# A fused attention kernel on eight cores: query and key projections in three single-pass products, their weights through the inverse area, and an addition of the second attention moved behind four key stackings

## The chip, the cores and the metric

The kernel runs on the 8 cores of one Trainium2 chip, as one launch. Each core has five engines with a row of instructions each: PE (matrix products), DVE (VectorE), ACT (ScalarE), POOL (GpSimd) and SP, which here only issues transfers. They wait for each other through semaphores. The metric is the device time of the slowest core in microseconds (us), as a median over runs; less is better. The matrix engine's clock has two levels, 1.2 and 2.4 GHz; the profile's granted clock of 1.00 is the higher.

## The reference, cut to what matters

Two transformer layers on x of 4 x 1024 x 128. The part that the change touches most is the attention of the first layer:

```python
q = einsum('btd,od->bto', x, wq)        # 16 heads of 64; the same for k, v
q, k = apply_rotary_emb(q), apply_rotary_emb(k)
scores = einsum('bhid,bhjd->bhij', q, k) * 64 ** -0.5   # causal
out = einsum('bhij,bhjd->bhid', softmax(scores), v)
out = einsum('btd,od->bto', out, wo)

x = x + layernorm(attention_0(layernorm(x)))
x = x + layernorm(silu_ffn(layernorm(x)))               # hidden 384
x = x + layernorm(attention_1(layernorm(x)))            # 16 heads of 8, biases, all 1024 keys
x = x + layernorm(encoder_with_moe(layernorm(x)))       # 4 x 1024 rows, 8 experts, top 2
```

All of it is float32, and the result has to agree with that closely.

## The kernel before, in words

Every core computes the whole first layer by itself; from the second attention on, each core keeps only its own 128 rows of each batch for the queries, and all 1024 rows for keys and values. So no core waits for another, and the eight run the same program.

**The first attention** goes over 4 batches by 8 head pairs, so 32 pairs (`ALL`), two heads of 64 to a pair, in the 128 partitions. For one pair `g`:

- `project(g, j)` (L478): four products of 128 x 128 weights with 512 tokens, j = 0, 1 for the two halves of the queries, 2, 3 for the keys. Weights `w0` and tokens `xT` are float32. The result goes into one of two banks (`bank[j % 2]`, tile `ms`).
- DVE turns them (rope), in `turn`: a product with the cosines and sines (`extra<-ms,area`, 128x1024), a shuffle, an addition into `qs` or `ks` (`area<-extra`).
- Queries and keys are split into a high and a low part in the format fp32r, which PE multiplies in one pass: ACT copies the high parts (`high_part`, `high_differences`), DVE and POOL subtract to get the low ones (`query_low_parts`, L1509 `ops<-area,ops`; `key_low_parts`). Scores are then three products, high x high, high x low, low x high.
- To have a maximum ahead of the exponentials, PE computes the high scores of the pair in nine `max_visit`s (L504, L512), and DVE reduces each visit (L1599). The maxima are turned on PE, negated on ACT (`minus_maxima`, which signals `rows_ready`), stored, and loaded again as two rows (`max_rows`, L357). PE adds them to the scores as a fourth product, ones times maxima (`st<-ops,ones_row`, L547), which waits for `rows0_loaded`.
- ACT takes exponentials, PE weighs the values (`weigh`, L573), POOL adds the exponentials up by keys (`add_keys`, L1385 to L1392, in ranges of columns), PE sums the partitions (`sum_keys`), and ACT copies the four sums out (`drain_sums` into `sums`).
- SP brings the sums into rows (`sums_to_rows`), DVE takes reciprocals, and SP stores these and loads them again, spread over 64 partitions per head (`spread_inverses`, L369 and L374: `area<-inverse`, 2 x 256 KB) into `inv`. DVE multiplies the pair's output by `inv` (`scale_out`, signal `scaled`), in one of 11 slots of `outT` (`SLOTS`).
- When the 8 pairs of a batch are through, `project_out` gives the output in two halves; it stands at the end of the pairs g % 8 = 1 and 2 of the next batch. ACT drains each half, DVE takes its statistics, POOL its inverse roots, ACT normalises it, and POOL adds it to x (`add_out`), one pair after another.

The pairs overlap: in the stretch of pair g, PE has the scores of g, the maximum visits of g+1 and g+2, the key projections of g+2 in its steps (`project(g + 2, KEYS_IN_STEP[kt])`), and the two query projections of g+3 at its end. All rows are written out by hand for each engine, in the order in which the engine goes through them. SP has one such row as well, and all its loads go through one queue.

**The weights before.** `load_wqk0(g + 3)` (L343) brings 128 KB of query and key weights into `w0[:, 0:2]`, after the rope of pair g+2 is through; `load_wv0` (L347) the value weights, 64 KB, into `w0[:, 2]`. In SP's row for pair g stand, in this order: `sums_to_rows(g-1)`, `load_wqk0(g+3)`, `spread_inverses(g-1)`, `load_wv0(g+2)`, `max_rows(g+1)`.

**The second attention** stacks 16 small heads into groups. ACT and DVE split keys and queries, POOL stacks keys (`stack_keys`, L1464, `parts<-parts,area`, two halves of 512 for each of four groups), DVE stacks the queries of the first batch (L336, `parts<-extra,area`), and PE takes maxima (L842) and scores (L862). At the joint, POOL first adds the ffn's last output to x (`add_down(B - 1)`, L1435, `x_all<-x_all,y`) and then stacks the first keys. While the second attention runs, DVE normalises the tokens of the batches to come (`tokens`, L1534).

## Time and profile before

| What | us |
|---|---|
| median of 3 runs | 1507.15 |
| lowest and highest run | 1506.81, 1531.26 |
| profiled execution, its own time | 1507.26 |
| its span (slowest core, 6) | 1505.5 |
| PE busy | 1339.8 (89%) |
| DVE busy | 1062.9 (71%) |
| POOL busy | 941.1 (63%) |
| ACT busy | 721.9 (48%) |

The span is the time from the first to the last instruction on the core; the profiled execution's own time is 1.8 us longer, for what lies around it. Busy times are sums of what the profiler recorded for instructions of one engine. The ends of matrix products are modelled, so PE's busy time says less than the times at which products start. A row of the timeline gives the start, the length, engine, line, operation, the tile written and the tiles read, then sizes; in brackets stands how long the engine was idle ahead of it, and what released it. The first attention takes some two thirds of the span, 32 pairs one after another, the second attention follows from about 1160 us on.

### The profile page before, as it was taken

The numbers are of one execution on the slowest core, as the hardware profiler recorded it, in microseconds if no ns is written. First come the engines' busy times: TensorE is split into PE (matmuls) and PEld (weight loads), VectorE is DVE, ScalarE is ACT, GpSimd is POOL, SyncE is SP. The second block draws the span as 40 slices with busy tenths as digits, with TensorE's granted clock in tenths as the row PEclk, the third lists the DMA queues.
The fourth block names the chain that finished last, engine by engine and source line by source line (L and its number), as shares of the span: only waits on it lengthen the run. The fifth ranks groups of instructions, "written<-read, shape, count | busy, mean of one in ns | idle before, by whom it ended". The sixth has DMA issues, their size and how long they took to land. (4 is left out here: it accounts for less than half of the span.)

```text
span 1505.5 us, 27866 instructions; the slowest of 8 cores (1501.9 to 1505.5 us)
## 1 busy us (share of the span) xinstructions
PE 1339.8 (89%) x10568; PEld 789.3 (52%) x10568; DVE 1062.9 (71%) x1779; ACT 721.9 (48%) x1095; POOL 941.1 (63%) x734
## 2 busy tenths in 40 slices
PE   3599999999999999999999999999997569996396
PEld 1255555555665555565555566555475245553164
DVE  4778888888779888778988867985346565662523
ACT  1044545454445554445654444555556456664032
POOL 1168888888779888777988767998543333320000
PEclk9599999999999999999999999999999679997598
DMA  4000110001000001000011000011131000000000
GB/s 114 6 7 21 35 27 21 21 25 37 21 22 21 21 26 36 21 22 21 21 25 37 21 21 22 21 24 46 29 103 55 0 1 2 2 1 2 0 1 8
DMA packets 19973, 36.38 MB, mean 24 GB/s; under 512 B 3904, under 2 KB 13824, under 8 KB 19456
## 3 DMA queue, kind: packets, MB, share of 16 engines
q1 hardware_dynamic: 19840, 34.59, 8.2%
q8 instruction: 85, 1.39, 0.4%
q14 instruction: 48, 0.39, 0.1%
HBM read 33.50 MB, written 0.52 MB: 23 GB/s over the span
## 5 line engine op out<-in xcount | busy, mean ns | idle before, releaser
L1392 POOL TENSOR_TENSOR area<-area 128x640 f32<-128x640 f32 (+5 forms) x256 | 338.8, 1350 | 2.9 <-ACT area L1088 2.7
L1599 DVE TENSOR_REDUCE mxs<-ms 128x2 f32<-128x1024 f32 (+3 forms) x283 | 237.2, 866 | 75.8 <-PE ms L512 70.4
L547 PE MATMUL st<-ops 64*128 64x512 f32 (+3 forms) x2304 | 276.3, 357 | 13.5 <-ACT area L1088 9.8
L1088 ACT ACTIVATE area<-st 128x1024 f32<-128x1024 f32 (+3 forms) x256 | 197.7, 805 | 186.0 <-PE st L547 103.0
L547 PEld LDWEIGHTS st<-ops 64*128 64x128 f32 x2304 | 195.9, 185 | 137.5 <-issue 109.7
L1509 DVE TENSOR_TENSOR extra<-ms,area 128x1024 f32<-128x1024 f32 x128 | 153.8, 1222 | 71.3 <-PE ms L483 70.9
L573 PE MATMUL av<-area 128*64 128x512 f32 (+3 forms) x1024 | 196.9, 498 | 0.0
L1392 POOL TENSOR_TENSOR area<-area,p_more 128x768 f32<-128x768 f32 (+3 forms) x128 | 175.9, 1394 | 1.7 <-ACT p_more L1088 1.6
L1344 POOL TENSOR_TENSOR rstd<-var,neghalf 128x4 f32<-128x4 f32 (+3 forms) x29 | 33.7, 1163 | 197.3 <-DVE var L1526 184.4
L1008 ACT ACTIVATE ops<-area 128x1024 fp32r<-128x1024 f32 x96 | 101.5, 1057 | 107.1 <-DVE area L1509 77.3
L1599 DVE TENSOR_REDUCE mxs<-st 128x2 f32<-128x1024 f32 (+2 forms) x101 | 121.2, 1205 | 39.1 <-PE st L504 22.7
L483 PE MATMUL ms<-xT,w 128*128 128x512 f32 x256 | 141.0, 657 | 3.7 <-ACT xT L1008 1.7
L1088 ACT ACTIVATE p_more<-st 128x1024 f32<-128x1024 f32 (+2 forms) x128 | 98.8, 805 | 86.1 <-PE st L547 47.6
L504 PE MATMUL ms<-ops 64*128 64x512 f32 (+1 forms) x566 | 111.0, 406 | 14.8 <-ACT area L1008 5.8
L1509 DVE TENSOR_TENSOR area<-extra 128x512 f32<-128x512 f32 x128 | 113.8, 892 | 4.2
L1841 DVE TENSOR_REDUCE mxs<-ms 128x1 f32<-128x512 f32 x128 | 85.3, 688 | 43.7 <-PE ms L842 43.4
L1008 ACT ACTIVATE area<-ms 128x512 f32<-128x512 f32 (+1 forms) x99 | 58.9, 596 | 111.3 <-PE ms L587 77.9
L573 PE MATMUL av<-p_more,area 128*64 128x512 f32 (+3 forms) x512 | 100.2, 498 | 0.0
L1464 POOL TENSOR_TENSOR parts<-parts,area 128x512 fp32r<-128x512 f32 x32 | 40.6, 1277 | 89.4 <-ACT area L1227 89.1
L842 PE MATMUL ms<-parts 128*128 128x512 f32 x128 | 64.6, 530 | 33.0 <-POOL parts L1464 15.7
L1563 DVE STREAM_SHUFFLE extra<-extra 128x512 f32<-128x512 f32 x128 | 94.0, 737 | 0.0
L573 PEld LDWEIGHTS av<-area 128*64 128x64 f32 x1024 | 60.6, 136 | 51.1 <-issue 34.9
(202 smaller groups left out, 2353.7 us busy)
## 6 DMA issues: line engine op xcount, KB each, us to landing
area<-inverse SPq DMA_DIRECT2D x64, 256.0 KB, 3.9
area<-wmoe SPq DMA_DIRECT2D x8, 514.0 KB, 13.2
w<-wl SPq DMA_DIRECT2D x32, 128.0 KB, 2.4
w<-wl SPq DMA_DIRECT2D x32, 64.0 KB, 1.9
rows<-area SPq DMA_DIRECT2D x128, 2.0 KB
area<-late SPq DMA_DIRECT2D x1, 1622.5 KB, 9.3
x_all<-x_in SPq DMA_DIRECT2D x1, 1536.0 KB, 15.2
area<-rope SPq DMA_DIRECT2D x1, 1024.0 KB, 11.8
```

What stands on the lines that cost most here:

```text
L483: nc.tensor.matmul(take(j % 2), w0[:, kind, :], xT[:, batch_of(g) % 2, c * CH:(c + 1) * CH], start=True, stop=True).then_inc(full_dve, 1)
L504: last[h] = nc.tensor.matmul(to[:, h, off:off + width], QH[u][r, i * P:(i + 1) * P], KH[g % 2][r, c * CH:c * CH + width], start=True, stop ...
L547: last[h] = nc.tensor.matmul(st_pair[c][:, h, a - c * CH:CH], k[r], q[r, a:z], start=(kt == 0 and n == 0), stop=(n == len(products) - 1), ...
L573: mm = nc.tensor.matmul(av[h * C0:(h + 1) * C0, a:z], v0[:, g % 2, kt, h * C0:(h + 1) * C0], p0[(TILES * g + kt) % SPARE][:, h, a:z], star ...
L842: nc.tensor.matmul(next_bank((m_free, 2 * H1 * b + j + 1)), queries1[:, b, n, g, :], keys1[:, b % 2, n, c * CH:(c + 1) * CH], start=True, ...
L1008: return nc.scalar.activation(dst, src, ACT.Copy)
L1088: nc.scalar.activation(p0[(TILES * g + kt) % SPARE][:, :, a:z], st_pair[c][:, :, a - c * CH:CH], ACT.Exp, scale=SCALE0).then_inc(exps, 1)
L1392: done = nc.gpsimd.tensor_tensor(total[:, cols], total[:, cols], this[:, cols], ALU.add)
L1509: return nc.vector.tensor_tensor(dst, a, b, op)
L1563: nc.vector.stream_shuffle(turned[:, j % 2, 1], turned[:, j % 2, 1], SWAP).then_inc(dve_own, own.up())
L1599: last = nc.vector.tensor_reduce(columns[:, c if i >= 4 else 2, :, i], source[:, :, off:off + width], AX.X, ALU.max)
L1841: nc.vector.tensor_reduce(mx[:, c, column:column + 1], source, AX.X, ALU.max).then_inc(m_free, 1)
```

## The change

**Projections.** A query or key projection is now three fp32r products, as the scores are: high weights x high tokens, high weights x low tokens, low weights x high tokens. ACT copies the high weights (`high_weights`, 128x256), DVE subtracts to get the low ones (`low_weights`), into a tile `halves`; the tokens are split the same way once per batch (`high_tokens`, `low_tokens`, 128x1024).

**Where the weights lie.** The raw weights are loaded into the second half of `inv`, the area of the spread inverses, and the sums of keys go into its first half. So the load of the weights of pair g+3 waits until `inv` has been used (`scaled`) instead of the rope, and `spread_inverses` waits for the low weights (`wl_ready`). The order of SP's row stays.

**The output projection** of a batch, and all that follows from it, stands one pair earlier (g % 8 = 0 and 1), and `outT` has 10 slots instead of 11.

**The second attention.** POOL's addition of the last ffn output goes behind the first four key stackings; its inverse roots stay in place. DVE takes the moments of the tokens of two later batches in steps of their own ahead of the normalisation, instead of together with it.

```diff
-SLOTS = PAIRS + 3
+SLOTS = PAIRS + 2
...
-        w0 = sb("w0", [P, 3, P])
+        w0 = sb("w0", [P, P])
...
+            halves = first.enter_context(nc.sbuf_tensor("halves", [P, 4, P], F32R))
+            XL = first.enter_context(nc.sbuf_tensor("tokens_low", [P, T], F32R))
...
+        XH, WH, WL = ops0[:, 13, :], halves[:, 0:2], halves[:, 2:4]
...
-        sums = cut(13312, CH)
+        sums, raw_weights = inv[:, 0:CH], inv[:, CH:CH + 2 * P]
...
             def load_wqk0(g):
-                sp.dma_start(w0[:, 0:2].rearrange("p k c -> p (k c)"), wl0[g % PAIRS][:, 0:2 * P]).then_inc(
+                if g > 0:
+                    sp.wait_ge(wl_ready, g)
+                if g > 4:
+                    sp.wait_ge(scaled, g - 4)
+                sp.dma_start(raw_weights, wl0[g % PAIRS][:, 0:2 * P]).then_inc(
                     wqk0_loaded, DMAS)
...
                 if g > 0:
                     sp.wait_ge(scaled, g)
+                sp.wait_ge(wl_ready, min(g + 5, ALL))
                 sp.wait_ge(inv_stored, DMAS * (g + 1))
...
                 if g + 3 < ALL:
-                    sp.wait_ge(rope_done, 2 * CHUNKS * (g + 3))
                     load_wqk0(g + 3)
...
-                    pe.wait_ge(wqk0_loaded, DMAS * (g + 1))
-                    pe.wait_ge(xT_ready, 2 * (batch_of(g) + 1))
-                nc.tensor.matmul(take(j % 2), w0[:, kind, :], xT[:, batch_of(g) % 2, c * CH:(c + 1) * CH],
-                                 start=True, stop=True).then_inc(full_dve, 1)
+                    pe.wait_ge(wl_ready, g + 1)
+                    pe.wait_ge(xl_ready, batch_of(g) + 1)
+                to, cols = take(j % 2), slice(c * CH, (c + 1) * CH)
+                for n, (w, x) in enumerate(((WH, XH), (WH, XL), (WL, XH))):
+                    mm = nc.tensor.matmul(to, w[:, kind, :], x[:, cols], start=(n == 0), stop=(n == 2))
+                mm.then_inc(full_dve, 1)
...
-                if g > PAIRS and g % PAIRS in (1, 2):
-                    project_out(batch_of(g) - 1, g % PAIRS - 1)
+                if g >= PAIRS and g % PAIRS in (0, 1):
+                    project_out(batch_of(g) - 1, g % PAIRS)
...
+            def high_weights(g):
+                act.wait_ge(wqk0_loaded, DMAS * (g + 1))
+                if g > 0:
+                    act.wait_ge(rope_done, 2 * CHUNKS * g)
+                copy(WH.rearrange("p k c -> p (k c)"), raw_weights).then_inc(wh_ready, 1)
...
             def drain_sums(g):
                 act.wait_ge(full_act, full.next())
                 if g > 0:
-                    act.wait_ge(sums_loaded, 4 * DMAS * g)
+                    act.wait_ge(scaled, g)
...
+                    if (kt, c) == (4, 1) and g + 3 < ALL:
+                        high_weights(g + 3)
+                    if (kt, c) == (4, 1) and g % PAIRS == PAIRS - 3 and batch_of(g) + 1 < B:
+                        high_tokens(batch_of(g) + 1)
...
-            add_down(B - 1)
+            roots_and_shifts(TILES)
...
                 if front:
                     stack_keys(b + 1, 1)
+                    if b < 0:
+                        add_down(B - 1, known=True)
...
+            def low_weights(g):
+                dve.wait_ge(wh_ready, g + 1)
+                low, high_part = (w.rearrange("p k c -> p (k c)") for w in (WL, WH))
+                tt(low, raw_weights, high_part.bitcast(F32), ALU.subtract).then_inc(wl_ready, 1)
...
                 if g + 2 < ALL:
                     query_low_parts(g + 2)
+                if g + 3 < ALL:
+                    low_weights(g + 3)
+                if g % PAIRS == PAIRS - 3 and batch_of(g) + 1 < B:
+                    low_tokens(batch_of(g) + 1)
...
+            def tokens_moments(n):
+                dve.wait_ge(ffn_added, n % B + 1)
+                moments(TILES, lambda i: x_all[:, n % B * TILES + i, :])
...
-                    if 0 <= b < B - 3 and s == OUTPUTS1_AT:
+                    if 0 <= b < B - 3 and s == OUTPUTS1_AT or b < 0 and s == STEPS1 - 2:
+                        tokens_moments(B + b + 3)
+                    if 0 <= b < B - 3 and s == OUTPUTS1_AT + 2:
                         tokens(B + b + 3)
```

How the rows of instructions move is shown at three places. Line numbers in rows of the changed kernel are its own.

SP, one pair of the first attention, before: the weights (`w<-wl`, 128x256), the store of the reciprocals, the two loads of spread inverses, the value weights and the two rows of maxima.

```order
L343 DMA w<-wl 128x256 [waits rope_done]
L369 DMA inverse<-rows 16x128 [waits inv_ready]
L374 DMA area<-inverse 64x1024 [waits inv_stored,scaled]
L374 DMA area<-inverse 64x1024
L347 DMA w<-wl 128x128 [waits values_ready]
L357 DMA ops<-mrows 1x8x128 [waits rows_ready]
L357 DMA ops<-mrows 1x8x128
```

The same place of the changed kernel:

```order
L356 DMA area<-wl 128x256 [waits scaled,wl_ready]
L382 DMA inverse<-rows 16x128 [waits inv_ready]
L388 DMA area<-inverse 64x1024 [waits inv_stored,wl_ready,scaled]
L388 DMA area<-inverse 64x1024
L360 DMA w<-wl 128x128 [waits values_ready]
L370 DMA ops<-mrows 1x8x128 [waits rows_ready]
L370 DMA ops<-mrows 1x8x128
```

The order is the same; the first load waits for other things, and the first load of inverses waits for `wl_ready` too, which DVE gives.

DVE, the second half of a pair, before: the joining of the maxima, the first visit of the next pair but one (`mxs<-st`), the low part of the queries (`ops<-area,ops`), four visits, and the scaling of the output (`area<-area`).

```order
L1605 TENSOR_REDUCE mxs<-mxs 128x2x4 [waits max_free]
L1599 TENSOR_REDUCE mxs<-st 128x2 [waits max_full1,max_full0,rows_ready]
L1509 TENSOR_TENSOR ops<-area,ops 128x1024 [waits hi_done]
L1599 TENSOR_REDUCE mxs<-st 128x2 [waits max_full1,max_full0]
L1599 TENSOR_REDUCE mxs<-ms 128x2 [waits max_full1,max_full0]
L1599 TENSOR_REDUCE mxs<-st 128x2 [waits max_full1,max_full0]
L1599 TENSOR_REDUCE mxs<-ms 128x2 [waits max_full1,max_full0]
L1509 TENSOR_TENSOR area<-area 128x1024 [waits av_free,inv_loaded]
```

The same place of the changed kernel:

```order
L1648 TENSOR_REDUCE mxs<-mxs 128x2x4 [waits max_free]
L1642 TENSOR_REDUCE mxs<-st 128x2 [waits max_full1,max_full0,rows_ready]
L1543 TENSOR_TENSOR ops<-area,ops 128x1024 [waits hi_done]
L1543 TENSOR_TENSOR halves<-area,halves 128x256 [waits wh_ready]
L1642 TENSOR_REDUCE mxs<-st 128x2 [waits max_full1,max_full0]
L1642 TENSOR_REDUCE mxs<-ms 128x2 [waits max_full1,max_full0]
L1642 TENSOR_REDUCE mxs<-st 128x2 [waits max_full1,max_full0]
L1642 TENSOR_REDUCE mxs<-ms 128x2 [waits max_full1,max_full0]
L1543 TENSOR_TENSOR area<-area 128x1024 [waits av_free,inv_loaded]
```

One instruction has come in, the subtraction that gives the low weights, between the low part of the queries and the second visit.

POOL, the joint to the second attention, before: the inverse roots of the last ffn output, its addition to x, eight stackings of keys, and roots of the second attention's tokens.

```order
L1344 TENSOR_TENSOR rstd<-var,neghalf 128x8 [waits var_ready]
L1349 TENSOR_TENSOR var<-mv,rstd 128x8 [waits rstd_ready]
L1435 TENSOR_TENSOR x_all<-x_all,y 128x1024 [waits down_read]
L1464 TENSOR_TENSOR parts<-parts,area 128x512 [waits k_split] x8
L1344 TENSOR_TENSOR rstd<-var,neghalf 128x2 [waits var_ready]
```

The same place of the changed kernel:

```order
L1375 TENSOR_TENSOR rstd<-var,neghalf 128x8 [waits var_ready]
L1380 TENSOR_TENSOR var<-mv,rstd 128x8 [waits rstd_ready]
L1496 TENSOR_TENSOR parts<-parts,area 128x512 [waits k_split] x4
L1467 TENSOR_TENSOR x_all<-x_all,y 128x1024 [waits down_read]
L1496 TENSOR_TENSOR parts<-parts,area 128x512 [waits k_split] x4
L1375 TENSOR_TENSOR rstd<-var,neghalf 128x2 [waits var_ready]
```

The addition has moved behind the first four stackings.

## Rows read from the trace of the kernel before

**Rows 1.** Windows, one pair: us, busy time (and count) by engine, granted clock, DMA.

```profile
571.15:601.30 30.15, 29.38 (x249) 16.39 (x247) 25.31 (x33) 15.04 (x22) 25.46 (x20) 1.00 0.11 27
```

**Rows 2.** Timeline of PE in that pair: projections, a visit, the product with the maxima.

```profile
573.20 1.98 PE L483 MATMUL ms<-xT,w 128*128 128x512 f32 x4
...
576.87 0.50 PE L504 MATMUL ms<-ops 64*128 64x512 f32 x2 [0.16 <-DVE extra L1509]
...
580.46 1.12 PE L483 MATMUL ms<-xT,w 128*128 128x512 f32 x2
...
601.19 0.42 PE L547 MATMUL st<-ops,ones_row 64*128 64x512 f32 x2
```

**Rows 3.** Timeline of DVE in that pair.

```profile
574.37 2.36 DVE L1509 TENSOR_TENSOR extra<-ms,area 128x1024 f32<-128x1024 f32 x2 [1.50 <-PE ms L483]
...
577.49 0.69 DVE L1509 TENSOR_TENSOR area<-extra 128x512 f32<-128x512 f32 x1
...
585.03 1.48 DVE L1509 TENSOR_TENSOR area<-extra 128x512 f32<-128x512 f32 x1
...
594.56 1.28 DVE L1509 TENSOR_TENSOR ops<-area,ops 128x1024 fp32r<-128x1024 f32 x1
596.64 1.23 DVE L1599 TENSOR_REDUCE mxs<-st 128x2 f32<-128x1024 f32 x1 [0.80 <-PE st L512]
```

**Rows 4.** Timeline of POOL in that pair: two additions of `add_keys`.

```profile
583.87 2.09 POOL L1386 TENSOR_TENSOR area<-p_more,area 128x896 f32<-128x896 f32 x1
...
594.70 2.28 POOL L1392 TENSOR_TENSOR area<-area 128x512 f32<-128x512 f32 x1
```

**Rows 5.** Timeline of PE in the second attention: score products in fp32r.

```profile
1304.22 0.70 PE L862 MATMUL st<-parts 128*128 128x512 f32 x2
...
1307.13 0.62 PE L862 MATMUL st<-parts 128*128 128x512 f32 x2
```

**Rows 6.** By line: duration in ns, min/median/max, first and last start, form.

```profile
L862 PE MATMUL st<-parts x128: 387/397/799, 1217.7 to 1379.2; 128*128 128x512 f32 x128
...
L483 PEld LDWEIGHTS ms<-xT,w x256: 186/189/337, 19.7 to 1005.3; 128*128 128x128 f32 x128
```

**Rows 7.** Timelines of DVE and POOL in the second attention: normalisations and stackings.

```profile
1221.61 8.34 DVE L1534 TENSOR_SCALAR area<-x_all,mv,rstd 128x128 f32<-128x128 f32 x8 [1.75 <-POOL rstd L1344]
...
1234.26 2.14 DVE L1534 TENSOR_SCALAR area<-x_all,mv,rstd 128x128 f32<-128x128 f32 x8 [1.76 <-POOL rstd L1344]
...
1221.87 5.30 POOL L336 TENSOR_TENSOR parts<-extra,area 32x512 fp32r<-32x512 f32 x4 [0.30 <-POOL rstd L1344]
```

**Rows 8.** Timeline of SP's queue in the pair of rows 1: issues and their length.

```profile
593.27 1.14 SPq L374 DMA_DIRECT2D area<-inverse  x2
596.52 0.34 SPq L347 DMA_DIRECT2D w<-wl  x1
596.91 1.40 SPq L357 DMA_DIRECT2D ops<-mrows  x2
```

**Rows 9.** The page's loads: count, KB each, median us from issue to landing.

```profile
area<-inverse SPq DMA_DIRECT2D x64, 256.0 KB, 3.9
...
w<-wl SPq DMA_DIRECT2D x32, 64.0 KB, 1.9
```

**Rows 10.** The DMA view, 0 to 10 us: the value weights of the first pair.

```profile
w<-wl SPq DMA_DIRECT2D x1, 64.0 KB, 9.0
```

**Rows 11.** Timeline of ACT at the start: a copy into fp32r.

```profile
31.89 1.06 ACT L1008 ACTIVATE ops<-area 128x1024 fp32r<-128x1024 f32 x1 [3.66 <-DVE area L1509]
```

**Rows 12.** Timelines of DVE, POOL and PE at and behind the joint to the second attention.

```profile
1163.34 2.82 DVE L336 TENSOR_TENSOR parts<-extra,area 32x512 fp32r<-32x512 f32 x4 [2.05 <-ACT extra L1241]
...
1171.89 2.34 POOL L1435 TENSOR_TENSOR x_all<-x_all,y 128x1024 f32<-128x1024 f32 x1 [8.58 <-ACT y L1054]
...
1176.77 1.19 PE L842 MATMUL ms<-parts 128*128 128x512 f32 x2 [15.70 <-POOL parts L1464]
...
1237.05 0.79 PE L842 MATMUL ms<-parts 128*128 128x512 f32 x1 [5.13 <-DVE mxs L1841]
```

More of the change, by code:

```diff
@@ L194, in block_program @@
         extra = sb("extra", [P, 4 * CH])
-        area = sb("area", [P, 13824 + SLOTS * T])
+        area = sb("area", [P, 13824 + SLOTS * T + T])
         def cut(a, n):
@@ L595, in project_out @@
                 if b < B - 1:
[L597 to L598 removed]
+                    pe.wait_ge(av_free, 2 * (PAIRS * (b + 1) + half) + 1)
+                    pe.wait_ge(rows_ready, PAIRS * (b + 1) + half + 2)
                     to = half1[0]
@@ L1044, in drain_x, with high_tokens @@
                         xT_ready if (b, half) != (B, 1) else turned_done, 1)
+            def high_tokens(b):
+                act.wait_ge(xT_ready, 2 * (b + 1))
+                copy(XH, xT[:, b % 2]).then_inc(xh_ready, 1)
             def drain_out(b, half):
@@ L1124, in _ @@
             values(0)
+            high_weights(1)
             minus_maxima(0)
@@ L1414, in _ @@
             for g in range(ALL):
-                if g > PAIRS and g % PAIRS in (4, 5):
-                    add_out(batch_of(g) - 1, g % PAIRS - 4)
+                if g > PAIRS and g % PAIRS in (3, 4):
+                    add_out(batch_of(g) - 1, g % PAIRS - 3)
                 for kt in range(1, TILES):
@@ L1425, in _ @@
                     key_low_parts(g + 2)
-                if g > PAIRS and g % PAIRS in (2, 3):
+                if g > PAIRS and g % PAIRS in (1, 2):
                     roots_and_shifts(4)
@@ L1429, in _, with add_down @@
                     roots_and_shifts(TILES)
-            def add_down(b):
-                roots_and_shifts(TILES)
+            def add_down(b, known=False):
+                if not known:
+                    roots_and_shifts(TILES)
                 pool.wait_ge(down_read, b + 1)
@@ L1662, in _ @@
             for g in range(ALL - 1):
-                half_out = g > PAIRS and g % PAIRS in (2, 3)
+                half_out = g > PAIRS and g % PAIRS in (1, 2)
                 next_tokens = g % PAIRS == PAIRS - 4 and batch_of(g) + 1 < B or g == ALL - 2
```

46 lines of the change are left out of this document (27 added, 19 removed).

## The prediction

> **What bounds the kernel now.** I read the page's list of engines first, then windows of single pairs of the first attention, then the timelines of one pair engine by engine, and at last the joint to the second attention. The page has PE ahead of all other engines. The windows view shows one pair as 30.15 us at granted clock 1.00, the full level of 2.4 GHz, with PE busy 29.38, DVE 25.31, ACT 15.04 and POOL 25.46 [rows 1]. So PE looks like the bound, and less PE work looks like time. But the busy time of PE is a modelled one, so the reader should look at who fetches what from whom inside the pair.
>
> Call T the start of a pair's two projections that end it, 573.20 [rows 2]. DVE takes up the first of them at 574.37, 1.17 after T, and multiplies both until 576.73 [rows 3]. Only then is the two-bank space free, and PE's visit stands at 576.87 with an idle 0.16 in front of it: DVE decides. DVE's shuffle, addition and reduction of that visit are what PE's column sums wait for, and from those GpSimd starts its additions; the one at 583.87 lasts until 585.96 [rows 4]. DVE's rope addition that comes at 585.03 takes 1.48 us, of which 0.55 lie behind 585.96, where its like at 577.49, with GpSimd idle, took 0.69 [rows 3]: with two inputs in SBUF it stood until GpSimd's instruction was over. The next product and so PE's next visit hang on that. From T to the last of the four products the pair is therefore a ring of DVE, POOL and PE; from there to the next T it is PE's own row of work, with no projection in it.
>
> **The change part by part.** (1) The matmuls. A full-precision projection of 512 columns is two records, and two projections take 1.98 [rows 2]. The new form is three single-pass records on the same 128 rows. The nearest rows are the second attention's score products, 128x128 on 512 columns in this number format: two in 0.62, or 0.70 behind another format [rows 5], each lasting 0.39 at the least [rows 6]. So the spacing is 0.62 - 0.39 = 0.23 and the first takes 0.70 - 0.39 = 0.31. The double projection becomes 0.31 + 4 x 0.23 + 0.39 = 1.62 instead of 1.98, each of the two single ones 0.31 + 0.23 + 0.39 = 0.93 instead of 1.12 [rows 2]. On PE that is 0.36 + 2 x 0.19 = 0.74 per pair, some 24 us over 32 pairs; with the idle 0.16 it is the upper bound of the gain, and nothing is the lower.
> What counts is when DVE gets its first operand: 0.93 plus the 0.05 by which DVE follows (1.17 less the 1.12 of one projection), 0.98 after T, or 1.00 with some doubt, instead of 1.17. The ring after it (two products, shuffle, addition, reduction, column sums, GpSimd's two copies and additions, the blocked rope addition) has the lengths it had: the single projections are done earlier, but DVE's addition at 585.03 stands before the same GpSimd instruction anyway. So I take 0.17 per pair, some 5 us in all.
>
> (2) The weights. ScalarE, busy half the pair [rows 1], copies 256 columns, which I cost at nothing: its idle time hides them, and if they were late the subtraction below would be, by as much. DVE gets a subtraction of 256 columns behind the low part of the queries (594.56, 1.28 us for 1024 columns), so about 0.3 us of its own by those columns, and behind it DVE sits idle for 0.80 [rows 3]. That cover would hide it. But the subtraction, too, has two inputs in SBUF, and GpSimd has an instruction standing since 594.70 that gets its turn when the query's one ends at 595.84, and runs until 596.98 [rows 4]. Where VectorE and GpSimd met on several instructions in a row they took turns: eight normalisations, 2.14 us when GpSimd leaves them alone, took 8.34 while GpSimd had four additions of 5.30 in the same stretch [rows 7]. So I let GpSimd go first, and the subtraction ends at 596.98 + 0.28 = 597.26; without that, at 596.15. DVE's reduction then starts at 597.26 instead of 596.64; PE asks for it two visits later, so I count the 0.6 as hidden, and 0.6 a pair if it is not.
> On the Trainium skill (SBUF — State Buffer, section "Who interferes with whom"): a VectorE instruction with two SBUF inputs and a GpSimd instruction that reads SBUF exclude each other for a whole instruction. The rows just named agree with it (1.48 against 0.55); by that rule it is the later end, 597.26, as well.
>
> (3) The queue, which the change does not name. The raw weights now lie inside the area of the inverse sums, so SP holds the load of the inverses until the subtraction of the pair is done, and behind it in SP's row stand the value weights and the two rows of maxima that PE needs for its product with the ones vector. Before: inverses issued at 593.27, value weights 596.52, maxima 596.91 to 598.31 [rows 8]. PE takes the maxima at 601.19 and does not wait [rows 2]. Now: inverses at about 597.3 (the earlier case: 596.2), two issues of 0.57, weights 0.39, maxima 1.40. The inverses land 3.9 after their issue [rows 9], the second so at 597.3 + 0.57 + 3.9 = 601.8. The maxima are issued last at 599.5; if they went past the inverses, with the 1.9 of the small weight load [rows 9] they would land at 601.4, 0.2 late. If they queue behind 512 KB of inverses, they land some 0.3 to 0.6 after those, about 602.3: 1.1 late. At the kernel's start the 64 KB load, issued behind larger ones, took 9.0 us [rows 10] instead of its 1.9, so I let loads of one queue keep their order and take 1.1 (both ends: 0 and 1.5). That wait stands on PE's own row from 601.19 to T, nothing absorbs it: DVE waits 1.50 for PE there already [rows 3].
> Per pair: -0.17 + 1.1 = +0.95, in the 28 pairs (1 to 28) that both spread inverses and split weights: +26.6.
>
> (4) Special pairs. Three pairs split the next batch's tokens: ScalarE 1.06 for 1024 columns [rows 11], DVE 1.28 and another GpSimd turn. Part of it lies under the wait of (3); +1 each. Six pairs take half an output's statistics behind the subtraction: no more than +0.5 each, and I count none. The output projection stands one pair earlier and now needs the last pair's scaling at once: with the inverses there at 601.8 and up to 2 for the multiplication that ends near 603.8, and PE comes to it behind the next pair's two projections, at 573.20 + 30.15 + 2 = 605.4. Nothing. Together +3.
>
> (5) The start. Before the first projection stand the tokens' copy, 1.06 [rows 11], their subtraction, 1.28 as in [rows 3], and weights of some 0.3: 2.6, of which the shorter projection gives back some 0.6. +2.
>
> (6) The second attention. PE waits 15.70 for GpSimd's first stacked keys, which stand behind an addition at 1171.89 that itself waited 8.58 for ScalarE [rows 12]. Now four stackings come first. The first chunk's keys are split before ScalarE turns to the queries; VectorE stacks queries from 1163.34 [rows 12] with the same pair of ports, so its four turns (2.82) and three of GpSimd's at 1.32, a quarter of the 5.30 in [rows 7], give 1170.1 as PE's start instead of 1176.77: -6.7. The bounds are the addition alone, -2.3, and the addition with its wait, 2.34 + 8.58, -10.9. Later DVE holds PE up for 5.13 with two normalisations of tokens [rows 12]; their moments now lie ahead, in stretches where DVE waits. I take the 5.13 as saved, 2 to 8 as bounds. Together -12.
>
> The profiled execution took 1507.26 us, 0.11 over the median of 1507.15. The sum: 1507.3 + 26.6 + 3 + 2 - 12 = 1526.9; I say 1527.
>
> **The rivals.** *The maxima are in time* (VectorE's subtraction goes before GpSimd's instruction, or loads pass each other). For it: by 596.2 + 5 = 601.2 the queue's delay would just fit; against it the taking of turns. Then 28 x 0.17 is 5 us gained: 1507.3 - 5 + 3 + 2 - 12 = 1495. This is the side opposite to mine: the point from which it decides is a subtraction that ends before 596.2.
> *PE's saving carries through*: if DVE's addition at 585.03 slips past GpSimd's instruction (0.69 instead of 1.48) and the maxima are in time, the whole 0.74 + 0.16 per pair could go: 1507.3 - 32 x 0.9 + 3 + 2 - 12 = 1472. Against it: GpSimd starts from the same column sums as the ring, so the two meet as before.
> *A longer wait*: the inverses collide with the other cores' loads or the half-output pairs add theirs, 1.7 a pair: 1507.3 + 28 x 1.53 + 3 + 2 - 12 = 1543.
> *The passes do not follow each other closely.* If every single-pass record had to wait out its own weight load, 0.19 by the median row [rows 6], the first product would come two loads, some 0.4, later than counted, and the ring with it: 1527 + 28 x 0.4 = 1538. The products of [rows 5] carry such loads and stand 0.23 apart, so little speaks for it. The Trainium skill (TensorE: Matmul & The Clock Gate, section "The mechanism") says that a weight load overlaps a running matmul only where the row groups differ, which would make this the rule for full-height projections; [rows 5] disagree with it.
>
> **How the numbers follow.** Forecast 0.55 (its own range 1516 to 1538), maxima in time 0.28, longer wait 0.10, saving carried through 0.05, exposed weight loads 0.02. The range takes in the first two and most of the third: 1486 to 1545. The bound of 2 per cent, about what a measurement of this kernel can tell from no change, is 1477 and 1537. Faster by more: the fourth case, 0.05. Slower by more: the longer wait, half of the exposed loads and a little of the forecast's upper edge, 0.10 + 0.01 + 0.03 = 0.14. Within: 0.81.
>
> **What would show it.** In the profile after: records of a projection 0.23 apart; the pair's first product 0.98 to 1.00 after T; the subtraction of 256 columns lasting over 1 us where it meets GpSimd; inverses issued 3 to 4 us later than before; PE idle ahead of the product with the ones vector, by DMA; a pair of 31.1 us; PE's first maximum of the second attention 6 to 10 us earlier relative to the ffn. The prediction is wrong if pairs take 30.0 or less, and wrong in its queue step if PE does not wait for the maxima.

## The result and the profile after

The changed kernel takes 1559.29 us (median of 4 runs, 1557.6 to 1563.06) where the kernel before takes 1507.14: a ratio of 1.0346, interval 1.0331 to 1.0361. It is slower by 52 us, on the side that was forecast but above the range. The profiled execution took 1563.06 us, with a span of 1561.2 on core 3. The cores now differ. This is the view of the cores, span and mean granted clock:

```profile
core 0: 1540.6 us, clock 0.951
...
core 3: 1561.2 us, clock 0.940
```

Cores 0, 2, 4 and 6 end at 1541 to 1547, cores 1, 3, 5 and 7 at 1555 to 1561; before, all eight lay between 1501.9 and 1505.5. Line numbers are those of the kernel that a row belongs to. One plain pair on core 3 in the timeline of PE, the answer to [rows 2]:

```profile
166.53 0.50 PE L560 MATMUL st<-ops,ones_row 64*128 64x512 f32 x2 [1.77 <-DMA ops<-mrows]
168.09 0.63 PE L560 MATMUL st<-ops,ones_row 64*128 64x512 f32 x2
170.31 0.50 PE L496 MATMUL ms<-ops,halves 128*128 128x512 f32 x1
170.65 0.39 PE L496 MATMUL ms<-tokens_low,halves 128*128 128x512 f32 x1
170.88 0.62 PE L496 MATMUL ms<-ops,halves 128*128 128x512 f32 x2
...
199.68 0.50 PE L560 MATMUL st<-ops,ones_row 64*128 64x512 f32 x2 [1.35 <-DMA ops<-mrows]
```

PE now idles 1.77 and 1.35 us ahead of the product with the ones vector, and a transfer ends the wait, the rows of maxima. Before, it did not wait there. DVE, POOL and SP in the same pair, the answers to [rows 3], [rows 4] and [rows 8]:

```profile
171.31 2.36 DVE L1543 TENSOR_TENSOR extra<-ms,area 128x1024 f32<-128x1024 f32 x2 [4.12 <-PE ms L496]
...
181.82 1.64 DVE L1543 TENSOR_TENSOR area<-extra 128x512 f32<-128x512 f32 x1
...
192.70 1.50 DVE L1543 TENSOR_TENSOR halves<-area,halves 128x256 fp32r<-128x256 f32 x1
...
186.88 7.04 POOL L1423 TENSOR_TENSOR area<-area 128x640 f32<-128x640 f32 x4
```

```profile
188.54 0.34 SPq L382 DMA_DIRECT2D inverse<-rows  x1
194.27 1.57 SPq L388 DMA_DIRECT2D area<-inverse  x2
195.88 0.56 SPq L360 DMA_DIRECT2D w<-wl  x1
196.49 1.40 SPq L370 DMA_DIRECT2D ops<-mrows  x2
```

The chain can be read off: the store of the reciprocals is issued at 188.54; the loads of the inverses, which wait for this store and for the low weights, are issued at 194.27, just behind the end of the subtraction of the low weights (192.70 + 1.50 = 194.20). From T (170.31) the issue comes at 23.96, against 20.07 before. The subtraction itself ends 0.28 behind GpSimd's additions (186.88 + 7.04 = 193.92). The rows of maxima follow 2.2 later; the second load of inverses lands at 199.09, and PE gets the maxima at 199.68.

Behind the wait something stands that no part of the prediction had. The windows view of core 3 (busy times of PE, PEld, DVE, ACT and POOL, then the granted clock), first three single stretches of a microsecond, then two pairs, the answer to [rows 1]:

```profile
165.00:166.00 1.00, 0.00 (x0) 0.00 (x0) 0.30 (x2) 0.82 (x1) 1.00 (x2) 1.00 0.08 15
167.00:168.00 1.00, 1.00 (x8) 0.82 (x6) 0.19 (x1) 0.86 (x1) 1.00 (x3) 0.50 0.00 0
171.00:172.00 1.00, 1.00 (x7) 0.54 (x5) 0.69 (x1) 0.03 (x1) 0.00 (x0) 1.00 0.00 0
...
166.50:199.70 33.20, 30.70 (x251) 17.79 (x251) 26.94 (x34) 15.69 (x22) 25.18 (x20) 0.95 0.08 24
199.70:231.60 31.90, 29.09 (x249) 16.94 (x249) 28.61 (x49) 15.58 (x22) 25.85 (x20) 1.00 0.09 25
```

PE was idle from 165, and behind that its granted clock is 0.50, the lower level of 1.2 GHz; by 171 it is back. A pair with such a spell takes 33.2 us, one without 31.9, where a pair before took 30.15. Summed over the 32 pairs, core 3 waits 33.4 us ahead of that product and runs 49.0 us at the lower level, core 0 22.1 and 18.0; before, both are nothing but for 0.9.

The second attention, the answer to [rows 12]:

```profile
1232.11 5.86 DVE L345 TENSOR_TENSOR parts<-extra,area 32x512 fp32r<-32x512 f32 x4 [1.71 <-ACT extra L1272]
...
1232.81 4.60 POOL L1496 TENSOR_TENSOR parts<-parts,area 128x512 fp32r<-128x512 f32 x3
...
1238.02 1.22 PE L855 MATMUL ms<-parts 128*128 128x512 f32 x2 [8.20 <-DVE parts L345]
...
1240.67 2.36 POOL L1467 TENSOR_TENSOR x_all<-x_all,y 128x1024 f32<-128x1024 f32 x1 [1.52 <-ACT y L1077]
```

PE waits 8.20 instead of 15.70, now for VectorE's queries, which take turns with GpSimd's key stackings (5.86 us instead of 2.82), and the addition comes behind PE's start. From the last pair's first product with the ones vector to the end of the span, the cores take 445.7 to 448.4 us, where before they took 458.7 to 462.3.

### The profile page after: what moved, and what is told of

Same layout as the page of the kernel before. It is cut to its first block and busy times, and to the rows that moved or that the text cites. A ratio compares the mean times of both kernels' runs of the same rounds, so it can differ in the third digit from the quotient of the medians.

```text
span 1561.2 us, 28253 instructions; the slowest of 8 cores (1540.6 to 1561.2 us)
## 1 busy us (share of the span) xinstructions
PE 1349.9 (86%) x10696; PEld 821.9 (53%) x10696; DVE 1142.5 (73%) x1815; ACT 742.5 (48%) x1131; POOL 943.9 (60%) x734
## 5 line engine op out<-in xcount | busy, mean ns | idle before, releaser
L1423 POOL TENSOR_TENSOR area<-area 128x640 f32<-128x640 f32 (+5 forms) x256 | 335.4, 1337 | 2.7 <-ACT area L1111 2.5
L560 PE MATMUL st<-ops 64*128 64x512 f32 (+3 forms) x2304 | 283.3, 364 | 7.7 <-ACT area L1111 5.7
L586 PE MATMUL av<-area 128*64 128x512 f32 (+3 forms) x1024 | 201.4, 508 | 0.0
L1375 POOL TENSOR_TENSOR rstd<-var,neghalf 128x4 f32<-128x4 f32 (+3 forms) x29 | 42.4, 1463 | 188.4 <-DVE var L1560 175.1
L1543 DVE TENSOR_TENSOR area<-extra 128x512 f32<-128x512 f32 x128 | 118.1, 925 | 4.5 <-DVE extra L1597 0.5
L496 PE MATMUL ms<-ops,halves 128*128 128x512 f32 x256 | 111.4, 457 | 6.2 <-DVE halves L1543 6.2
L1416 POOL COPY area<-area 128x128 f32<-128x128 f32 x42 | 12.6, 300 | 167.0 <-ACT area L1021 155.2
L496 PEld LDWEIGHTS ms<-ops,halves 128*128 128x128 f32 x256 | 51.5, 201 | 73.2 <-issue 30.6
```

Source lines behind the costliest of these rows:

```text
L496: mm = nc.tensor.matmul(to, w[:, kind, :], x[:, cols], start=(n == 0), stop=(n == 2))
L560: last[h] = nc.tensor.matmul(st_pair[c][:, h, a - c * CH:CH], k[r], q[r, a:z], start=(kt == 0 and n == 0), stop=(n == len(products) - 1), ...
L586: mm = nc.tensor.matmul(av[h * C0:(h + 1) * C0, a:z], v0[:, g % 2, kt, h * C0:(h + 1) * C0], p0[(TILES * g + kt) % SPARE][:, h, a:z], star ...
L1375: nc.gpsimd.tensor_tensor(rstd[:, 0:n], var[:, 0:n], neghalf[:].broadcast_to([P, n]), ALU.pow).then_inc(rstd_ready, 1)
L1423: done = nc.gpsimd.tensor_tensor(total[:, cols], total[:, cols], this[:, cols], ALU.add)
L1543: return nc.vector.tensor_tensor(dst, a, b, op)
```

## The experiments

Times of an experiment are the profiled execution's; ratios are to the kernel before, run on the same chip. A pair's length is worked out from the starts of PE's first product with the ones vector in one pair and the next; "index 3" is every pair whose number is 3 modulo 8, counted that way.

### e1: the weights in columns of their own

```diff
-        w0 = sb("w0", [P, P])
+        w0 = sb("w0", [P, 3, P])
...
-        sums, raw_weights = inv[:, 0:CH], inv[:, CH:CH + 2 * P]
+        sums, raw_weights = inv[:, 0:CH], w0[:, 0:2].rearrange("p k c -> p (k c)")
...
-                if g > 4:
-                    sp.wait_ge(scaled, g - 4)
...
-                sp.wait_ge(wl_ready, min(g + 5, ALL))
```

> The changed kernel with one thing undone: the raw weights get 256 columns of their own, as before, so the load of the inverses no longer waits for the low weights. Theory Q (the queue: inverses held, maxima late, PE idle ahead of the product with the ones vector, and the granted clock falls after that idle time): no such idle time in any pair, granted clock of plain pairs back at 1.00, plain pairs of 30.0 us, and in all 1495 to 1510 us; what is then left over 1495 is the price of the special pairs. Rival W (the work itself: VectorE's extra subtraction and the three-pass projections lengthen the ring, or ScalarE waits for the sums' area, which is still shared here): plain pairs stay over 31 us, 1535 or more.

Measured: 1525.1 us, ratio 1.0098 (1.0059 to 1.0137). No pair waits for the maxima any more, and plain pairs take 29.98 to 30.03 on all cores at the full clock (one of index 7, 30.5). Rival W falls, theory Q holds for the plain pairs, but the total is 15 us above the upper end of what Q expected, so the rest was far larger than thought. It sits in two pairs of a batch, in three of the four batches each: index 3 takes 33.7 on core 5, where a pair with the same work took 30.15 before (index 4 there, because the output projection stood one pair later), and index 5 takes 36.8 to 37.3 (31.38 before). Index 6 is about 1 longer, index 4 by 0.2 to 0.8. The timeline of DVE, POOL and PE at the beginning of a pair of index 3, core 5:

```profile
425.52 0.50 DVE L1672 TENSOR_SCALAR mv<-mv 128x4 f32<-128x4 f32 x1
425.94 3.49 DVE L1540 TENSOR_TENSOR area<-area 128x1024 f32<-128x1024 f32 x1
...
425.94 2.40 POOL L1403 TENSOR_TENSOR ops<-area,ops 128x1024 fp32r<-128x1024 f32 x1
...
426.11 0.50 PE L493 MATMUL ms<-ops,halves 128*128 128x512 f32 x1
...
431.84 0.50 PE L514 MATMUL ms<-ops 64*128 64x512 f32 x2 [2.54 <-DVE extra L1540]
```

VectorE's scaling of the output arrives at 425.94, just as GpSimd starts its subtraction of the keys (2.40 us), and takes 3.49. The same scaling in the kernel before, in the pair with the same work (index 4), came through ahead of GpSimd, which then had to wait:

```profile
450.96 1.55 DVE L1509 TENSOR_TENSOR area<-area 128x1024 f32<-128x1024 f32 x1
...
451.40 3.36 POOL L1375 TENSOR_TENSOR ops<-area,ops 128x1024 fp32r<-128x1024 f32 x1
...
451.38 1.98 PE L483 MATMUL ms<-xT,w 128*128 128x512 f32 x4
```

Against T (426.11 in e1, 451.38 before) VectorE comes 0.25 us later and GpSimd 0.19 earlier, so VectorE's lead of 0.44 is gone, and it loses 2 us; PE then idles 2.54, and its clock falls to the lower level for 3.41 us. In the pair of index 5 it is an instruction on 8 columns that is caught, `mv<-mv` (0.47 before):

```profile
490.51 2.43 DVE L1672 TENSOR_SCALAR mv<-mv 128x8 f32<-128x8 f32 x1
...
490.53 2.38 POOL L1403 TENSOR_TENSOR ops<-area,ops 128x1024 fp32r<-128x1024 f32 x1
```

It has one input in SBUF, not two. The Trainium skill (SBUF — State Buffer, section "Who interferes with whom") names `tensor_scalar` among what can contend with GpSimd in its two-port modes; the row agrees with it (2.43 against 0.47).

### e2: the rows of maxima ahead of the inverses

```diff
-                if g > 0:
-                    spread_inverses(g - 1)
                 if g + 2 < ALL:
                     sp.wait_ge(values_ready, 2 * (g + 2))
                     load_wv0(g + 2)
                 if g + 1 < ALL:
                     max_rows(g + 1)
+                if g > 0:
+                    spread_inverses(g - 1)
```

> The changed kernel, with the value weights and the two rows of maxima issued ahead of the inverses' store and loads in SP's row; the inverses still wait for the low weights. Theory Q: PE no longer waits for the maxima and the clock stays up, but the inverses land some 2 us later than in the changed kernel, behind the end of VectorE's row for the pair, so VectorE takes the next pair's first projection late, by 0 to 1 us: plain pairs of 30.0 to 31.0, 1500 to 1530 us. Rival W: no gain against the changed kernel's 1559.

Measured: 1581.5 us, ratio 1.0489 (1.0399 to 1.058), worse than the change itself. The wait for the maxima is gone, as expected, but plain pairs take 34.0. Timelines of SP, DVE and PE, core 0:

```profile
163.81 1.08 SPq L382 DMA_DIRECT2D inverse<-rows  x1
166.39 1.16 SPq L388 DMA_DIRECT2D area<-inverse  x2
...
170.84 1.67 DVE L1543 TENSOR_TENSOR area<-area 128x1024 f32<-128x1024 f32 x1 [3.46 <-DMA area<-inverse]
...
174.92 0.66 PE L517 MATMUL ms<-ops 64*128 64x512 f32 x2 [2.88 <-DVE extra L1543]
```

The delay of the inverses was misjudged: their store, too, now stands behind the rows, and their loads go out 2.58 behind it, so the inverses land far behind the end of VectorE's row, and VectorE waits 3.46 for them ahead of its first product; PE idles 2.88, and the clock falls 22 times in the 31 pairs (76.6 us at the lower level). In both orders of the held queue, what stood last was late.

### e3: the second attention alone

The kernel before, with the two edits on the second attention from the change's diff and nothing else.

> The kernel before with only the part on the second attention (the last addition behind four stackings, the moments of the tokens ahead of their normalisation). The traces show the stretch behind the first attention 12 to 13 us shorter in the changed kernel: if that is this part's doing alone, 1494 to 1496 us, with the first attention as before. If a part of it comes from the first attention's end being shifted, 1497 to 1503.

Measured: 1494.4 us, ratio 0.9916 (0.9883 to 0.9949). The first attention takes 969 to 970 us as before (before: 969.1 to 969.9), the stretch behind it 445.9 to 449.0. The gain of 12.7 us is this part's alone. This is the fastest kernel of the study that computes everything, faster than both.

### e4: the hold alone

```diff
                 if g > 0:
                     sp.wait_ge(scaled, g)
+                if g + 3 < ALL:
+                    sp.wait_ge(max_free, visits_before(g + 3, 1) + 1)
```

> The kernel before with nothing but a hold: the loads of the inverses wait until VectorE is through with the pair's visit that follows the low part of the queries, 0.7 us later in the pair than the changed kernel's low weights end. Projections, weights and pools are as before. Theory Q: PE idles 1.2 to 2.5 us per pair ahead of the product with the ones vector, the granted clock falls behind it on some cores in some pairs, and the time is 1545 to 1590 us. Rival W: the queue has room, within 10 us of before.

Measured: 1614.1 us, ratio 1.0695 (1.0614 to 1.0776): the effect of Q, beyond its upper end. A hold in front of the two loads of inverses, with no other work, costs 107 us. Timeline of PE and a window, core 1:

```profile
620.33 0.50 PE L549 MATMUL st<-ops,ones_row 64*128 64x512 f32 x2 [1.74 <-DMA ops<-mrows]
621.90 0.64 PE L549 MATMUL st<-ops,ones_row 64*128 64x512 f32 x2
...
621.00:624.00 3.00, 3.00 (x20) 1.62 (x16) 0.26 (x1) 1.99 (x2) 2.89 (x2) 0.50 0.03 5
```

On core 1, the slowest, the waits sum up to 58.3 us and the time at the lower clock to 95.6. If PE loses half of the latter, 58.3 + 47.8 = 106 is nearly the whole difference. Some 0.7 us more hold than in the change made the waits longer (1.98 in the median against 1.28) and let the clock fall in 27 pairs instead of 9, on the same core.

### e5: without the subtraction of the low weights

The kernel of e1, with VectorE's subtraction left out and the waits for it taken off; from the fourth pair on, PE multiplies old low weights.

```diff
-                if g + 3 < ALL:
-                    low_weights(g + 3)
```

> The kernel of e1 (weights in columns of their own), with VectorE's subtraction of the low weights left out from the fourth pair on, so that PE multiplies old low weights: all matrix products stay, one VectorE instruction per pair goes. In e1 plain pairs take 30.0 us, but the pairs with half an output's moments (index 3 of 8) 33.7 and those with the tokens' moments (index 5) 36.8. Theory R (a lost race: VectorE's row ends some 0.3 us later for the subtraction, so in these pairs a small instruction of the moments or the scaling arrives just behind the start of GpSimd's 2.4 us subtraction of the keys and stands until it is over; PE idles some 2.5 us and its clock falls for 3.4 us): index 3 falls to 30.2 to 31, index 5 to 32 to 34, in all 1498 to 1510 us. Rival S (the output projection's shift by a pair, or the token split, has this price by itself): 1517 or more.

Measured: 1496.3 us, ratio 0.992 (0.99 to 0.994). On core 5 index 3 falls from 33.7 to 30.05, index 5 to 31.72 (once to 35.46, where the race is lost all the same), index 6 to 30.0, and plain pairs stay at 29.99. One VectorE instruction of 256 columns per pair was the whole 29 us between e5 and e1. Theory R holds in kind, but its ranges were missed: index 3 and the total came out below them, index 5 twice below and once above. Rival S expected 1517 or more here, with the shift and the token split both still in, and falls.

### e6: the shifted output projection alone

The kernel before, with the change's lines on `project_out`, `drain_out`, `normalise_out`, `add_out` and `half_out`, and 10 slots.

> The kernel before with only the output projection and what follows it one pair earlier, and 10 slots instead of 11. Theory R: the race is still won without the extra subtraction, every pair as before but for the moved ones, 1503 to 1512 us. Rival S: the pairs of index 3 and 5 rise by 3 to 5 us each, 1517 to 1535.

Measured: 1507.0 us, ratio 1.0006 (0.9992 to 1.0019). Index 3 takes 30.17, index 4 30.38, index 5 31.4. The shift costs nothing by itself, which is the second count against rival S.

### e7: without the later low tokens

The kernel of e1; from the second batch on, PE multiplies old low tokens.

```diff
-                if g % PAIRS == PAIRS - 3 and batch_of(g) + 1 < B:
-                    low_tokens(batch_of(g) + 1)
```

> The kernel of e1, with the subtraction of the low tokens left out for the second to fourth batch (old low tokens are multiplied): all matrix products stay, three VectorE instructions of 1024 columns go. Theory R: only PE's wait of some 1.5 us late in the pair of index 5, and the 1.3 us by which index 6 is longer than a plain pair, go: 36.8 to 35 or 35.5 and 31.3 to 30.0, in all 1514 to 1520 us; the 2.3 us race at the beginning of index 5 stays. Rival T (the token split is the whole price of index 5): 36.8 falls to 31.4, in all 1505 to 1509.

Measured: 1523.0 us in the profiled execution, ratio 1.0074 (1.0048 to 1.0099), 0.0024 under e1, with intervals that overlap. Index 6 falls to 30.0 as expected. Index 5 falls to 33.5 on core 5, between the two theories, and to 35.06 on core 0, as theory R had it, and index 3 moves to between 32 and 35, with spells of the lower clock that differ by core. The total hides part of the gain: core by core the first attention is 3.5 to 12.6 us shorter than in e1, 8 in the median, but on cores 0 and 1, the slowest here, the stretch behind it took 455.8 and 458.1 us, against 445.5 to 448.1 on the others. So beside the subtraction of the weights the token split has a price of some 8 us, in index 5 and 6; how much of it is the split's own length and how much the races that shift with it, this run doesn't part.

### e8: the scaling ahead of the last visit

The kernel of e1, in another order.

```diff
-                visits(g + 2, 1, 2, 3, 4)
+                visits(g + 2, 1, 2, 3)
...
                 if g > 0:
                     scale_out(g - 1)
+                visits(g + 2, 4)
```

> The kernel of e1 with all its work, only VectorE's order changed: the moments and the scaling of the output go ahead of the last of the five visits (a reduction out of PSUM), so that what stands at the row's end when GpSimd starts its subtraction of the keys has no second input in SBUF. Theory R: index 3 falls from 33.7 to 30.2 to 31, index 5 from 36.8 to 32.5 to 34, plain pairs stay at 30.0 to 30.2, in all 1500 to 1510 us. Rival S: no gain, or a loss because PE's next projections wait for the later visit, 1520 or more.

Measured: 1539.1 us, ratio 1.0156 (1.0111 to 1.0202, which overlaps with e1's), so no gain over e1 is seen. On core 5, index 3 falls only to 31.8 to 32.6 and index 5 to 35 to 36.5, plain pairs rise to 30.3, and index 2 rises from 36.8 to 38.1. Timelines of DVE and PE, core 5, index 3:

```profile
425.00 0.78 DVE L1672 TENSOR_SCALAR mv<-mv 128x4 f32<-128x4 f32 x1
425.69 1.55 DVE L1540 TENSOR_TENSOR area<-area 128x1024 f32<-128x1024 f32 x1
427.17 1.21 DVE L1639 TENSOR_REDUCE mxs<-ms 128x2 f32<-128x1024 f32 x1
...
428.53 0.47 PE L493 MATMUL ms<-ops,halves 128*128 128x512 f32 x1 [1.76 <-DVE mxs L1639]
```

The race is won, the scaling takes 1.55 instead of 3.49. But the last visit now frees its bank at 428.4, and PE's projections wait 1.76 for it. Rival S's second half (PE waits for the later visit) was right: this order only moved the loss to another instruction.

### e9 and e10: less work for GpSimd

```diff
-                    done = nc.gpsimd.tensor_tensor(total[:, P:T], before[:, P:T], this[:, P:T], ALU.add)
+                    z = T if g == 0 else 2 * P
+                    done = nc.gpsimd.tensor_tensor(total[:, P:z], before[:, P:z], this[:, P:z], ALU.add)
```

In e9 this edit stands in the kernel before, in e10 in e5. The sums of keys leave the cut columns out, so the results of both are not those of the reference.

> The kernel before, with GpSimd's first addition of each head's keys cut from 896 to 128 columns from the second pair on (the sums of keys leave those columns out), so that GpSimd is some 3.6 us less busy per pair and its 2.1 us instruction no longer stands in the way of VectorE's rope addition. If a ring of VectorE, GpSimd and PE bounds the plain pair, as the prediction has it, the pair of 30.15 us gets shorter, to 29.2 to 29.9. If PE's own row of work bounds it (29.4 us busy), it stays at 30.1 or more.

> The kernel of e5 (three-pass projections, weights in columns of their own, no low weights from the fourth pair on) with the same cut of GpSimd's first additions. Beside e5's plain pair of 29.99 us and that of e9. If the ring hides what PE saves, then without the blocked addition the three-pass form brings more than the 0.16 us by which e5 and the kernel before differ: 0.3 to 0.74 less than e9's pair. If PE's saving is not real, the difference stays at 0.16 or less.

Measured, one execution each: 1525.9 and 1505.6 us. Plain pairs take 30.17 to 30.24 in e9 and 29.87 in e10. So e9 missed: the pair did not get shorter. Timelines of DVE and POOL in e9, core 4, first in a plain pair, then at the beginning of a pair of index 4:

```profile
530.11 1.51 DVE L1510 TENSOR_TENSOR area<-extra 128x512 f32<-128x512 f32 x1
...
529.26 4.05 POOL L1393 TENSOR_TENSOR area<-area 128x768 f32<-128x768 f32 x2 [1.50 <-ACT area L1088]
...
712.57 3.44 DVE L1510 TENSOR_TENSOR area<-area 128x1024 f32<-128x1024 f32 x1
...
712.59 2.34 POOL L1375 TENSOR_TENSOR ops<-area,ops 128x1024 fp32r<-128x1024 f32 x1
```

The next addition of GpSimd, which waits for exponentials, has taken the place of the shortened one, and the rope addition stands as long as before. e10's pair is 0.30 to 0.37 shorter than e9's, just inside what was expected for a ring, but as the edit had not freed the rope addition, that could not be read as meant. The question of what bounds the pair stayed open with this pair of runs. A by-product is plain: with GpSimd less busy, the kernel before got 19 us slower, because GpSimd now reaches its subtraction of the keys sooner and wins the race there. With T at 713.07 it starts 0.48 ahead of T, where it started 0.02 behind T before, and VectorE's scaling takes 3.44 (index 5 mostly takes 34.6, index 4 33.6, with a spell of the lower clock in some of them).

### e11 and e12: the same saving in two places

```diff
-                for n, (w, x) in enumerate(((WH, XH), (WH, XL), (WL, XH))):
+                passes = ((WH, XH), (WH, XL), (WL, XH))[:1 if j == 0 else 3]
+                for n, (w, x) in enumerate(passes):
...
```

e11 has j == 0 as shown, e12 has j == 3; both stand on e5, and leave the low parts out of that one projection.

> The kernel of e5, with the first of a pair's four projections (j = 0, the one VectorE waits for at T) cut to its first pass, high weights by high tokens, so that the low parts are left out there: 0.46 us less of PE's work per pair, ahead of VectorE's first product. If the ring from T bounds the plain pair, it falls from 29.99 by the 0.46, to 29.45 to 29.65 us. If PE's row bounds it, the same.

> The kernel of e5, with the last of the four projections (j = 3, which VectorE takes up without a wait behind the blocked rope addition) cut to its first pass: the same 0.46 us less of PE's work per pair, in another place. If the ring bounds the plain pair, it stays at 29.9 to 30.05 us. If PE's row of work bounds it, it falls to 29.45 to 29.65 as in e11.

Measured: 1484.4 and 1497.3 us. The starts of the product with the ones vector in two neighbouring pairs, timeline of PE, first e5, then e11, then e12:

```profile
539.60 0.42 PE L560 MATMUL st<-ops,ones_row 64*128 64x512 f32 x2
...
569.59 0.42 PE L560 MATMUL st<-ops,ones_row 64*128 64x512 f32 x2
```

```profile
532.71 0.44 PE L561 MATMUL st<-ops,ones_row 64*128 64x512 f32 x2
...
562.26 0.44 PE L561 MATMUL st<-ops,ones_row 64*128 64x512 f32 x2
```

```profile
539.64 0.44 PE L561 MATMUL st<-ops,ones_row 64*128 64x512 f32 x2
...
569.65 0.44 PE L561 MATMUL st<-ops,ones_row 64*128 64x512 f32 x2
```

29.99, 29.55 and 30.01. Two passes of 0.23 us taken away ahead of VectorE's first product give 0.44 to 0.46 per pair; the same two passes taken away where VectorE is not waiting give nothing. So the ring bounds the plain pair, not PE's row of work.

## Why the prediction was wrong

The direction and the chain of the queue were right, the size was not. A ladder of ratios times 1507 shows where the 52 us lie: the second attention alone -12.7 (e3); with the projections, the splits and the shift but without the weights' subtraction -12 (e5); with that subtraction +15 (e1); with the hold +52 (the change). The forecast was +20. Of the 32 us between the two, 27 are the subtraction, which had been taken as hidden (steps 2 and 4), and 6 are the hold, forecast as 28 x 1.1 = 31 and measured as 37 (step 3). The steps of the ladder depend on each other: the hold alone cost 107 in the kernel before (e4, where it was 0.7 longer).

- **Step 1, the matmuls.** Right. Passes stand 0.23 apart (170.65, 170.88), the first 0.34 ahead; VectorE's first product starts 1.00 behind T instead of 1.17; plain pairs without a wait take 29.99, a gain of 0.16 where 0.17 was forecast. e11 and e12 show the reason given, the ring, and so the rival in which PE's whole saving carries through falls. The rival of exposed weight loads falls too. The rule of the Trainium skill that the prediction set beside it (TensorE: Matmul & The Clock Gate, section "The mechanism") has weight loads overlap a running matmul only where the row groups differ; the trace disagrees with it here, as full-height passes with their own weight loads follow each other in 0.23, and the load for the second pass stands at 170.42, where the first runs from 170.31 for 0.50.
- **Step 2, the subtraction.** Its end was forecast 24.06 behind T, and it ended 23.9 behind it; GpSimd did go first. What failed is the next sentence, that the 0.6 by which VectorE's row comes later is hidden. In plain pairs it is. In the pairs with moments it makes VectorE lose a race against GpSimd's subtraction of the keys, which it had won before (e1, e5); a change of some 0.4 in who comes first was enough.
- **Step 4, the special pairs.** This is the term that was most off: 3 us were put down for them, and they cost 27 with the hold taken away (e1 less e5). In the change itself the races cost less: on core 3 the nine pairs of index 3, 5 and 6 in the batches that have the extra work are 24 us longer than in e6, 8 of them waits for the maxima, where in e1 on core 5 they are 30 longer. The step looked at what the added instructions last, not at what the instructions behind them would meet.
- **Step 3, the queue.** The mechanism was right, in each link: inverses issued 3.9 later, weights and maxima behind them, the rows landing behind the inverses, PE idle ahead of the product with the ones vector. The wait of 1.1 per pair is 0.86 to 0.96 in the median on the even cores and 1.22 to 1.35 on the odd ones. But the term stopped at the wait. It stands in 25 pairs, not 28. Behind it PE's clock falls in some pairs, 1 to 5 of them on even cores and 9 to 13 on odd ones, each such spell of 3.4 us costing up to half its length. On core 3, 13 of the 14 spells in the first attention stand right behind a wait for the maxima. Taking the hold away gave 37 (the change less e1). e4 shows both parts by themselves, and that they nearly add up to the whole difference.
- **Step 5, the start.** 2 us were forecast, and none can be told from the scatter: the first product with the ones vector starts between 72.5 and 75.8 on the cores before, and between 73.2 and 75.9 after.
- **Step 6, the second attention.** Right: -12 forecast, -12.7 measured by itself (e3). Both parts came as forecast: counted from the last pair's product with the ones vector, PE starts its first maximum 5.6 earlier on core 0 in e3 (6.7 forecast), and the later wait for VectorE, 4.92 before on that core and 5.13 on core 6, is gone.

The nearest rival was the longer wait, which had 1543 and named the other cores' loads. The odd cores do wait 0.3 to 0.4 us longer than the even ones, but at 1.22 to 1.35 they stay short of its 1.7, and whether other cores' loads are the reason no run shows; its other part, that pairs with half an output would add to it, was right in place and wrong in kind: they lose a race against GpSimd (e1), not time in the queue.

Open stays why odd cores wait longer, why the clock falls behind some waits and not behind others of the same length, and how much of the token split's price is its own (e7).

## What to carry to other kernels

When a buffer gets a second use, write down each transfer that its new wait holds back, and what stands behind that in the same queue: here a hold of 3.9 us in front of 512 KB made two 4 KB rows late, and in e4 PE's waits of some two microseconds cost four fifths as much again in clock. When an instruction is added to a full row, look not only for idle time that hides it but for the next instruction of another engine that shares a resource: a shift of 0.4 us in who comes first lost 2 us and a spell of the clock, eight columns or a thousand alike (e1). To know what bounds a pair, take the same work away in two places (e11, e12); that answers in two runs what busy shares do not.

## What the runs showed of the hardware

- PE's granted clock fell from 1.00 to 0.50 (from 2.4 to 1.2 GHz) beside waits for the maxima as short as 1.03 us (core 5 of the changed kernel), but not beside each: of two waits of 1.35 us on core 3, at 199.68 and at 787.59, the first was followed by a pair at 1.00, the second by a spell at 0.50. On e4's core 1 it fell in 27 of the 29 pairs that waited.
- From the issue of the second row of maxima to PE's product, the median is 2.39 to 2.52 us on cores 0, 2, 4 and 6 and 2.81 to 2.92 on cores 1, 3, 5 and 7, in the changed kernel and in e4 alike. The Trainium skill (HBM Reference, section "Specifications (TRN2)") says that two cores share a memory domain; that this is the cause, and why it is the odd one that comes second, no run here shows.
- VectorE's instruction on 8 columns stood for 2.43 us while GpSimd's ran, and a kernel with less work on GpSimd was 19 us slower (e9).
